# Attention scores over 64-row halves of the partitions, with the masks added to the projections by short products

### Which function is being tuned?

```python
def _ln_c(v, eps=1e-06):
    m = jnp.mean(v, axis=-1, keepdims=True)
    s = jnp.var(v, axis=-1, keepdims=True)
    return (v - m) / jnp.sqrt(s + eps)

def _na2d(q, k, v, ksize):                      # 8 heads, ksize 7
    _, _, H, W, _ = q.shape
    sh = _starts(H, ksize)                      # clip(i - 3, 0, n - 7)
    sw = _starts(W, ksize)
    logits = []
    for a in range(ksize):
        k_row = jnp.take(k, sh + a, axis=2)
        for b in range(ksize):
            k_ab = jnp.take(k_row, sw + b, axis=3)
            logits.append(jnp.einsum('bhijd,bhijd->bhij', q, k_ab))
    attn = jax.nn.softmax(jnp.stack(logits, axis=-1), axis=-1)
    out = jnp.zeros_like(q)
    idx = 0
    for a in range(ksize):
        v_row = jnp.take(v, sh + a, axis=2)
        for b in range(ksize):
            v_ab = jnp.take(v_row, sw + b, axis=3)
            out = out + attn[..., idx][..., None] * v_ab
            idx += 1
    return out

x = x + (_na2d(q, k, v, 7) @ w_proj + b_proj)   # q, k, v from _ln_c(x) @ w_qkv + b_qkv
t = t + mixture_of_experts_0(_ln_t(t))          # 8 experts, top 2, 128 -> 256 -> 128, relu
x = x + scan_and_gate(_ln_c(x))
t = t + mixture_of_experts_1(_ln_t(t))          # 8 experts, top 2, 128 -> 512 -> 128, gelu
```

### Which lines change?

Channels of a pair of heads now lie in one half of the partitions (rows 0 to 63) and those of another pair in the other half (rows 64 to 127): 32 rows of channels, 2 of maxima and 20 of masks in each. A query-side product covers two heads (352 columns) over 64 rows; a key-side product one head (176 columns) over 64 rows, the halves taken in turn. The mask tables are loaded once as 20 rows of 1,152 elements, rounded by ScalarE, and put into the projections' PSUM banks by four products over 20 rows that stand ahead of TensorE's first transposes; the projections are added on top with 96 output rows. ScalarE rounds the attention weights (512 columns where it was 384) ahead of the standard deviations, and then the masks. The key side is written by two instructions of 128 rows on each of ScalarE and VectorE, where it was four of 64 rows. Turned maxima are copied by VectorE for one half and by ScalarE for the other. The zero fills of both sides go. Score, value and sum banks change places.

```diff
-CHANNELS = GROUP * HEAD_DIM
-MAX_ROW = 96
-MASK_ROWS = MAX_ROW + GROUP - CHANNELS
+
+HALF = 64
+PAIR = 2
+PAIR_CHANNELS = PAIR * HEAD_DIM
+MAX_ROW = PAIR_CHANNELS
+MASK_ROW = MAX_ROW + PAIR
+MASK_ROWS = 2 * (IMG_H - 7 + 1)
+BLOCK = HALF + PAIR_CHANNELS
+QK = 4 * BLOCK
+QKV = QK + C
...
     firsts = IMG_H - WINDOW + 1
-    query = np.zeros((MASK_ROWS, GROUPS, B, IMG_H, IMG_W), np.float32)
-    key = np.zeros((MASK_ROWS, HEADS, B, IMG_H, IMG_W), np.float32)
+    query = np.zeros((MASK_ROWS, B, IMG_H, IMG_W), np.float32)
+    key = np.zeros((MASK_ROWS, B, IMG_H, IMG_W), np.float32)
     for i in range(IMG_H):
-        query[starts(IMG_H)[i], :, :, i, :] = 1.0
-        query[firsts + starts(IMG_W)[i], :, :, :, i] = 1.0
+        query[starts(IMG_H)[i], :, i, :] = 1.0
+        query[firsts + starts(IMG_W)[i], :, :, i] = 1.0
         for first in range(firsts):
             if not first <= i < first + WINDOW:
-                key[first, :, :, i, :] = MASKED
-                key[firsts + first, :, :, :, i] = MASKED
-    for h in range(HEADS):
-        key[MAX_ROW - CHANNELS + h % GROUP, h] = 1.0
-    return query.reshape(MASK_ROWS, -1), key.reshape(MASK_ROWS, -1)
-
-
-def build(nc, x, attn_w, cols, rows, identity, query_table, key_table, small_w, b2_rows, expert_pick, ffn0_w, conv_w, ffn1_w, out):
+                key[first, :, i, :] = MASKED
+                key[firsts + first, :, :, i] = MASKED
+    place = np.zeros((MASK_ROWS, P), np.float32)
+    for half in range(P // HALF):
+        for r in range(MASK_ROWS):
+            place[r, HALF * half + MASK_ROW + r] = 1.0
+    return np.concatenate([t.reshape(MASK_ROWS, -1) for t in (query, key, place)], axis=1)
...
+        mask_raw = probs[0:MASK_ROWS, 0, 0:2 * TOKENS + P]
+        masks = h_hi[0:MASK_ROWS, 0:3, :].rearrange("r a b -> r (a b)")[:, 0:2 * TOKENS + P]
...
-        S_BANK = [0, 4, 0, 4]
+        S_BANK = [4, 0, 4, 0]
 
         COMBINE_TURNED, WEIGHTS_FROM = ((1, 1), (1, 1)), ((2, 0), (1, 3))
-        PROJ_BANK = [4, 5, 0, 1]
+        PROJ_BANK = [0, 1, 4, 5]
...
+                sp.dma_start(mask_raw, mask_table).then_inc(ld_masks, 16)
                 sp.dma_start(row[:, :], rows.partition_broadcast(P)).then_inc(ld_rows, 16)
-                sp.wait_ge(masks_zeroed, 2)
-                sp.dma_start(k_side[CHANNELS:CHANNELS + MASK_ROWS, :, :], key_table.rearrange(
-                    "r (h t) -> r h t", h=HEADS)).then_inc(ld_masks, 16)
-                sp.dma_start(q_side[CHANNELS:CHANNELS + MASK_ROWS, :, :], query_table.rearrange(
-                    "r (g t) -> r g t", g=GROUPS)).then_inc(ld_masks, 16)
...
-                nc.gpsimd.memset(k_side[:, 0:GROUP, :], 0.0)
-                nc.gpsimd.memset(q_side[:, :, :], 0.0).then_inc(masks_zeroed, 1)
-                nc.gpsimd.memset(max_cols[:, :, :], 0.0)
+                nc.gpsimd.memset(max_cols[:, :, :, :], 0.0)
                 for g in range(GROUPS):
                     for half in range(GROUPS):
                         nc.gpsimd.memset(ones_pad[:, g, HEAD_DIM * half:HEAD_DIM * (half + 1)], float(half == g))
                 nc.gpsimd.memset(v_pad[:, :, :, :], 0.0).then_inc(consts_ready, 1)
                 pool.wait_ge(attn_hi_ready, 1)
-                nc.gpsimd.tensor_tensor(attn_lo[:, :], attn_raw[:, 0:3 * C], attn_hi[:, :].bitcast(F32),
+                nc.gpsimd.tensor_tensor(attn_lo[:, :], attn_raw[:, 0:QKV], attn_hi[:, :].bitcast(F32),
...
+                act.wait_ge(ld_attn, 16)
+                nc.scalar.activation(attn_hi[:, :], attn_raw[:, 0:QKV], ACT.Copy).then_inc(attn_hi_ready, 1)
                 std_dev(0, COL_EPS6)
-                act.wait_ge(ld_attn, 16)
-                nc.scalar.activation(attn_hi[:, :], attn_raw[:, 0:3 * C], ACT.Copy).then_inc(attn_hi_ready, 1)
+                act.wait_ge(ld_masks, 16)
+                nc.scalar.activation(masks, mask_raw, ACT.Copy).then_inc(masks_ready, 1)
                 high_rows(0)
 
                 act.wait_ge(qk_in_psum, 2)
-                for h in range(GROUP):
-                    nc.scalar.activation(k_side[0:CHANNELS, h, :], ps[0:CHANNELS, 5, :], ACT.Identity,
-                                         bias=col[0:CHANNELS, COL_BK + h:COL_BK + h + 1],
-                                         scale=col[0:CHANNELS, COL_HEAD + h:COL_HEAD + h + 1]).then_inc(k_act_ready, 1)
-                act.wait_ge(qk_in_psum, 4)
-                nc.scalar.activation(q_side[0:CHANNELS, 1, :], ps[0:CHANNELS, 7, :], ACT.Identity,
-                                     bias=col[0:CHANNELS, COL_BQ + 1:COL_BQ + 2]).then_inc(q_act_ready, 1)
+                for s in range(PAIR):
+                    nc.scalar.activation(k_side[:, s, :], ps[:, 1, :], ACT.Identity,
+                                         bias=col[:, COL_BK + s:COL_BK + s + 1],
+                                         scale=col[:, COL_HEAD + s:COL_HEAD + s + 1]).then_inc(k_act_ready, 1)
+                act.wait_ge(qk_in_psum, 3)
+                nc.scalar.activation(q_side[:, 1, :], ps[:, 2, :], ACT.Identity,
+                                     bias=col[:, COL_BQ + 1:COL_BQ + 2]).then_inc(q_act_ready, 1)
...
+                def max_rows(b):
+
+                    act.wait_ge(max_t_in_psum, b + 1)
+                    own = slice(b * PER_IMAGE, (b + 1) * PER_IMAGE)
+                    at = HALF + MAX_ROW
+                    turned = ps[at:at + PAIR, 3, :].rearrange("p (c q) -> p c q", c=GROUPS)
+                    nc.scalar.activation(q_side[at:at + PAIR, :, own], turned, ACT.Copy).then_inc(max_rows_act, 1)
+
+                max_rows(0)
                 for n in range(4):
+                    if n == 1:
+                        max_rows(1)
                     for j in range(HEADS // 2):
                         act.wait_ge(st_in_psum, HEADS // 2 * n + j + 1)
                         width = 2 * SEEN
-                        nc.scalar.activation(probs[:, n, j * width:(j + 1) * width], ps[:, j, 0:width], ACT.Exp,
+                        nc.scalar.activation(probs[:, n, j * width:(j + 1) * width], ps[:, 4 + j, 0:width], ACT.Exp,
...
-                nc.vector.memset(k_side[CHANNELS:P, GROUP:HEADS, :], 0.0).then_inc(masks_zeroed, 1)
...
-                nc.vector.tensor_scalar(q_side[0:CHANNELS, 0, :], ps[0:CHANNELS, 4, :], col[0:CHANNELS, COL_BQ:COL_BQ + 1],
+                nc.vector.tensor_scalar(q_side[:, 0, :], ps[:, 0, :], col[:, COL_BQ:COL_BQ + 1],
                                         None, ALU.add).then_inc(q_dve_ready, 1)
-                dve.wait_ge(qk_in_psum, 3)
-                for s in range(GROUP):
-                    h = GROUP + s
-                    nc.vector.tensor_scalar(k_side[0:CHANNELS, h, :], ps[0:CHANNELS, 6, :],
-                                            col[0:CHANNELS, COL_HEAD + s:COL_HEAD + s + 1],
-                                            col[0:CHANNELS, COL_BK + h:COL_BK + h + 1],
+                dve.wait_ge(qk_in_psum, 4)
+                for s in range(PAIR):
+                    nc.vector.tensor_scalar(k_side[:, PAIR + s, :], ps[:, 3, :],
+                                            col[:, COL_HEAD + s:COL_HEAD + s + 1],
+                                            col[:, COL_BK + PAIR + s:COL_BK + PAIR + s + 1],
                                             ALU.mult, ALU.add).then_inc(k_dve_ready, 1)
...
-                    turned = ps[MAX_ROW:MAX_ROW + GROUP, 7, :].rearrange("p (g q) -> p g q", g=GROUPS)
-                    nc.vector.tensor_copy(q_side[MAX_ROW:MAX_ROW + GROUP, :, own], turned).then_inc(max_rows_ready, 1)
+                    turned = ps[MAX_ROW:MAX_ROW + PAIR, 3, :].rearrange("p (c q) -> p c q", c=GROUPS)
+                    nc.vector.tensor_copy(q_side[MAX_ROW:MAX_ROW + PAIR, :, own], turned).then_inc(max_rows_ready, 1)
...
+                pe.wait_ge(masks_ready, 1)
+                for bank, n in enumerate((0, 2, 1, 3)):
+                    table = slice(TOKENS * (n // 2), TOKENS * (n // 2 + 1))
+                    nc.tensor.matmul(ps[:, bank, :], masks[:, 2 * TOKENS:], masks[:, table], start=True, stop=False,
+                                     skip_group_check=True)
                 pe.wait_ge(ld_id, 16)
                 turn_rows(0)
 
-                pe.wait_ge(attn_lo_ready, 1)
-                for bank, n in enumerate((0, 2, 3, 1)):
-                    own = slice(CHANNELS * n, CHANNELS * (n + 1))
-                    rows_product(0, ps[0:CHANNELS, 4 + bank, :], attn_hi[:, own], attn_lo[:, own], n == 0).then_inc(qk_in_psum, 1)
+                for bank, n in enumerate((0, 2, 1, 3)):
+                    own = slice(BLOCK * n, BLOCK * (n + 1))
+                    out, w_h, w_l = ps[0:BLOCK, bank, :], attn_hi[:, own], attn_lo[:, own]
+                    if n == 0:
+                        for half in range(2):
+                            pe.wait_ge(x_hi_ready, half + 1)
+                            nc.tensor.matmul(out[:, pair(half)], w_h, x_hi[:, pair(half)], start=False, stop=False,
```

(158 more changed lines are left out.)

9 lines of the change are left out of this document (4 added, 5 removed).

### Where does the old version spend its time?

The page is one execution under the profiler, slowest core; times in us unless marked ns, Lnnn a source line. Parts: engine busy times, 40 slices in busy tenths (PEclk is TensorE's granted clock), DMA queues, the critical chain, the costliest instruction groups (busy, mean ns, idle before and its releaser), DMA issues.

```text
span 187.9 us, 2500 instructions
## 1 busy us (share of the span) xinstructions
PE 151.0 (80%) x809; PEld 118.5 (63%) x809; DVE 146.9 (78%) x310; ACT 111.1 (59%) x182; POOL 73.5 (39%) x53
## 2 busy tenths in 40 slices
PE   0679999995599999984878004599799999999993
PEld 0439998983386767743647003398587778777873
DVE  6765778968867777996599999996877858766973
ACT  3371795595277586851689800003999797779820
POOL 8500599049500235352039999800000222123230
PEclk9999999999558999999789955569999999999999
DMA  5999036405710000000000000000000000000001
GB/s 150 161 190 370 14 101 218 136 0 162 224 64 2 0 0 0 0 0 5 0 0 0 0 0 0 0 0 0 0 3 0 0 2 3 3 0 0 0 0 56
DMA packets 3836, 8.76 MB, mean 47 GB/s; under 512 B 664, under 2 KB 1960, under 8 KB 3788
## 3 DMA queue, kind: packets, MB, share of 16 engines
q1 hardware_dynamic: 3824, 8.61, 15.9%
HBM read 8.35 MB, written 0.26 MB: 46 GB/s over the span
## 4 chain that ended last, share of the span: by engine, by line
PE 32%; DVE 18%; ACT 3%; POOL 1%; issue 1%; DVEq 0%
PE ps L844 8%; PE ps L845 7%; PE ps L848 7%; PE ps L868 3%; PE ps L1049 2%; PE ps L1021 2%; DVE h_full L813 1%; DVE h_full L815 1%; DVE h_full L800 1%; DVE probs L803 1%; PE ps L1079 1%; DVE h_full L797 1%; POOL acc L338 1%; DVE probs L793 1%; DVE h_full L798 1%; DVE x_tok L763 1%
## 5 line engine op out<-in xcount | busy, mean ns | idle before, releaser
L714 DVE TENSOR_TENSOR h_lo<-h_full,h_hi 128x512 fp32r<-128x512 f32 x48 | 39.5, 835 | 13.3 <-ACT h_hi L464 13.1
L463 ACT ACTIVATE h_full<-ps,col 128x512 f32<-128x512 f32 x48 | 33.4, 697 | 12.5 <-DVE h_lo L714 5.3
L464 ACT ACTIVATE h_hi<-ps,col 128x512 fp32r<-128x512 f32 x48 | 33.2, 691 | 0.0
L338 POOL TENSOR_TENSOR acc<-acc,term 128x512 f32<-128x512 f32 x12 | 18.2, 1517 | 37.0 <-DVE term L730 37.0
L319 POOL TENSOR_TENSOR w_lo<-w_raw,w_hi 128x1024 fp32r<-128x1024 f32 x12 | 29.7, 2501 | 7.7 <-ACT w_hi L407 7.7
L844 PE MATMUL ps<-x_hi,w_hi 128*128 128x512 f32 x48 | 20.9, 436 | 1.0 <-ACT h_hi L464 1.0
L844 PE MATMUL ps<-h_hi,w_hi 128*128 128x512 f32 x48 | 19.7, 410 | 0.0
L848 PE MATMUL ps<-h_lo,w_hi 128*128 128x512 f32 x48 | 19.1, 398 | 0.6 <-DVE h_lo L714 0.6
L845 PE MATMUL ps<-x_hi,w_lo 128*128 128x512 f32 x48 | 19.6, 408 | 0.0
L848 PE MATMUL ps<-x_lo,w_hi 128*128 128x512 f32 x48 | 19.6, 407 | 0.0
L845 PE MATMUL ps<-h_hi,w_lo 128*128 128x512 f32 x48 | 19.0, 397 | 0.0
(11 more groups left out here) (189 smaller groups left out, 329.7 us busy)
## 6 DMA issues: line engine op xcount, KB each, us to landing
w_raw<-in_ffn_w SPq DMA_DIRECT2D x12, 512.0 KB, 4.0
h_full<-in_key_table SPq DMA_DIRECT2D x1, 576.0 KB
conv_raw<-in_conv_w SPq DMA_DIRECT2D x1, 448.0 KB, 12.0
x_tok<-in_x SPq DMA_DIRECT2D x1, 256.0 KB, 2.8
attn_raw<-in_attn_w SPq DMA_DIRECT2D x1, 256.0 KB, 3.2
out<-x_tok SPq DMA_DIRECT2D x2, 128.0 KB, 1.9
row<-in_rows SPq DMA_DIRECT2D x1, 204.0 KB, 5.2
term<-in_query_table SPq DMA_DIRECT2D x1, 144.0 KB
```

Of the source, the lines that this page charges most:

```text
L338: nc.gpsimd.tensor_tensor(acc[:, :], acc[:, :], term[:, s, :], ALU.add).then_inc(f["acc_step"], 1)
L463: nc.scalar.activation(h_full[:, at, :], bank, func, bias=bias)
L464: nc.scalar.activation(h_hi[:, at, :], bank, func, bias=bias).then_inc(f["h_ready"], 1)
L714: nc.vector.tensor_tensor(h_lo[:, at, :], h_full[:, at, :], h_hi[:, at, :].bitcast(F32), ALU.subtract).then_inc(f["lo_ready"], 1)
```

### How fast was the old version?

| what | value |
|---|---|
| median of 3 runs | 190.66 us |
| profiled execution, span | 187.9 us |
| TensorE busy | 151.0 us (80%), 809 instructions |
| VectorE busy | 146.9 us (78%) |
| ScalarE busy | 111.1 us (59%) |
| GpSimd busy | 73.5 us (39%) |
| moved by DMA | 8.76 MB |

### Faster or slower?

Change in run time: +4.9%.

The changed kernel takes 199.52 us (median of 4 runs, 198.72 to 200.52) against 190.69 us before: ratio 1.0486, 95% interval 1.0421 to 1.055. The forecast was 189.2 us. The profiled execution has a span of 196.9 us, 9.0 more than before.

A forecast was written before the change was run, and what follows sets the result against it. The prediction took the attention's relay between engines, up to GpSimd's block after the last exponentials, as the bound; that block starting 1 to 2 us earlier, centre 1.5, gave 190.66 - 1.5 = 189.2 us, range 187.0 to 191.6.

The forecast's parts named there:

- the sum: Whole kernel: GpSimd's block after the last exponentials starts 1 to 2 us earlier, centre 1.5; 190.66 - 1.5 = 189.2 us.
- start of the first maxima: VectorE's first maxima, at 16.71 us before: between 1.5 us earlier and 0.5 us later.
- second maxima to GpSimd's block, full clock: Attention behind the maxima: products and denominators take about 1.5 us off, ScalarE's new copy of maxima gives 0.6 back.
- the rival: Attention: halves don't overlap or TensorE's clock lowers, later start uncovered, 192.8 us; slower by over 1% had 0.14.
- The maxima stay serial on VectorE at 1.62 us each with values and angles between: Attention on VectorE: maxima keep their serial order, so halved score products there buy nothing.
- the relay: Attention stretch: work handed between engines, from VectorE's maxima at 16.71 us to GpSimd's weight differences at 40.19.
- The start: Ahead of the first transposes: added roundings and mask products move them from 5.52 to 8.6 us; 1 us is regained.
- The projections keeping 0.43 us each if 96 columns run as 64 did: TensorE's projections ahead of the first maxima: pace unchanged at 0.43 us, 628 ns each, overlapped.
- The two halves overlap: TensorE's scores: if 64-row products in both halves overlap, 20.4 us of scores fall to about 10.
- The gain behind the second maxima: ScalarE's 16 exponentials set the pace: about 1.5 us off, 0.6 given back by ScalarE's copy of maxima.

### Why was the prediction wrong?

The prediction was 189.2 us, 1.5 us faster; the kernel became 8.8 us slower. **The main cause is a collision the sum did not hold:** a step of VectorE's angle tables, 128x1 elements with two operands in SBUF, lasted 7.35 us where it had lasted 0.16, because GpSimd's run of weight differences was under way. It stands in VectorE's order ahead of the second maxima, which everything to the end of the attention needs. With GpSimd held back until the angles were done, and nothing else changed, the changed kernel took 190.84 us instead of 199.52; with the angle steps moved ahead of the key side's writes, 189.5 us.

The 8.8 us between the starts of GpSimd's second block, the four weight differences that wait for the last exponentials (40.19 us before, 48.99 after), are, from the traces:

| term | predicted | measured | from |
|---|---|---|---|
| start of the first maxima | -1.5 to +0.5 | +1.9 | 16.71 to 18.64 us |
| the angle step, between first and second maxima | 0 | +7.2 | 0.16 to 7.35 us |
| second maxima to GpSimd's block, full clock | about -0.9 | -2.8 | 19.4 us before, 16.6 with GpSimd held back |
| the same, lower clock in the changed kernel | only in the rival | +2.5 | 19.1 against 16.6 us |

Point by point:

- "The maxima stay serial on VectorE at 1.62 us each with values and angles between": the order was right, but the angle chain was carried over at its old length, a term of nothing that measured 7.2 us. This is the step that failed. The prediction had itself named two small VectorE instructions (the second layer norm, 4.82 us) that stretch until GpSimd is finished, and did not ask which other VectorE work would meet GpSimd if either moved. Both did: the relay came 1.9 us later, and GpSimd's run began at 17.37 us instead of 20.89. In the kernel before the chain had ended 0.05 us ahead of that run, and its last step with two operands 0.23 us ahead. That trace also held the warning: the rotation step at 30.16 us, of the same size and kind, took 2.40 us beside GpSimd. With the chain in the kernel before made to wait until the scan's weights were rounded, that kernel took 205.89 us, with the same instruction at 11.23 us; in the execution traced, the chain was late for other reasons too.
- The start: the transposes, at 5.52 us before, were forecast at 8.6 and came at 10.05. The weight rounding began at 5.95 us, where it had begun at 5.17: it waited 2.06 us for its load, which had grown from 256 to 320 KB, and now held back the standard deviations and the mask rounding behind it. The four mask products took 2.07 us together. The first two normalized tiles took 2.23 us instead of 0.60, as they had moved into GpSimd's work on the attention weights. The first maxima came at 18.64, so that 2.6 of these 4.5 us came back, where about 1 was forecast to. With the old order of the start and the angles ahead, they came at 18.17 instead of 19.53 and the kernel took 188.0 us. The size of this term was missed, by 1.4 us past its range.
- The projections keeping 0.43 us each if 96 columns run as 64 did: they did, up to 15.2 us. But 0.43 us is not the pace of that shape: products of the same 96 columns went on at 0.23 us from there.
- The two halves overlap: a set of key-side scores took 1.46 us where it took 2.55, both at a granted clock of 1.00, and with the angles ahead all scores took 12.6 us of TensorE where 20.4 had been and about 10 was forecast. The Trainium skill, TensorEngine Tiling (Array Packing), section Tiling Modes, says that different tiles of the array can load weights and multiply in parallel; the trace agrees, 1.46 against 2.55 us.
- The gain behind the second maxima was right in kind and put too low: 2.8 us at full clock against 1.5 less 0.6 (16.6 us in each of three kernels with the collision taken away: GpSimd held back, the angles ahead, the angles ahead with the old order of the start). The changed kernel kept 0.3 of it, since TensorE stood idle 8.15 us and its granted clock (full speed is 2.4 GHz, 0.50 is 1.2 GHz) fell: 1.00 from 22 to 25 us, 0.54 from 25 to 30, while TensorE did nothing, and 0.50 from 30 to 35. The kernels with the collision taken away show 1.00 from 20 to 40 us. The lower clock followed the stall; it did not cause it.
- The rival named as strongest, halves that don't overlap or a lower clock from less active TensorE, with the later start uncovered (192.8 us), was not what happened: with the collision gone the clock stayed full and the kernel was faster.

What the change is worth without the collision: with the angles ahead in both kernels, 189.5 against 191.84 us, about 1%; the 95% intervals of their ratios only just touch.

What stays open: whether the removed mask loads alone moved GpSimd's run. A useless load of 704 KB in their place left it where it was (200.79 us), as it did not delay the scan's weights; a load of the old shape, into 36 partitions, was not tried. And whether the kernel before collides by itself at times: 10 of 38 of its executions took 204.4 to 208.1 us, what it takes with the collision brought about by a wait (204.2 to 207.3), while none of 40 executions of the kernels with the chain kept clear of GpSimd took more than 193.8 us. A late mask table followed by a lower clock, as in the traced execution of that collision, would do it; none of the ten was traced, so this is not shown.

### What carries over to other kernels?

Before moving work in time, list the instructions of VectorE with two tensor operands in SBUF (and those whose durations in the trace already exceed their size) that stand ahead of something critical, and ask what GpSimd does at their new times; a 0.16 us instruction can cost GpSimd's whole run. Look at margins too: a chain whose last exposed step is clear of a collision by 0.23 us is not free to be shifted. Put such small chains where GpSimd is idle, or let GpSimd wait for them: here it waited 3.1 us and the kernel gained 8.7.

### What was unexpected of the hardware?

- The VectorE instruction with two operands in SBUF did not wait for one GpSimd instruction but for the whole run: issued at 21.66 us, it passed the starts of GpSimd's next differences at 22.07, 24.37 and 26.66 and ended with the last one at 29.0. The one-operand 128x128 normalizations of the kernel before, in contrast, got one in between GpSimd's differences: the first took 2.52 us from 44.80, the second 2.38 from 47.24, against 2.3 us for a difference. The Trainium skill, SBUF — State Buffer, section Who interferes with whom, says that a VectorE instruction with two SBUF inputs contends with a GpSimd instruction that reads SBUF, and that whoever issues first has the shared ports for the whole instruction while the other is blocked. The trace agrees on the first; by the second the wait would have ended at about 22.1 us, 0.4 us after issue, and the measured 7.35 us decide.
- A VectorE instruction of the same chain with one tensor operand (0.15 us at 21.47), the maxima and the value writes (one operand in PSUM) ran at their usual length beside GpSimd.
- TensorE's projections ran at 0.43 us each until 15.2 us and at 0.23 us after it, with a granted clock of 1.00 shown throughout; in three of the kernels made for the experiments the change came at 10.6, 14.2 and 16.4 us. 0.43 us is also the pace of products of that length at a granted clock of 0.50 (53 to 57 us of the kernel before). The granted figure alone does not tell the pace in the first 15 us.
